# Small constants of a convolution, attention and FFN kernel: VectorE and ScalarE wait for them at their first use instead of ahead of their first instruction

**Profile.** One profiled execution on the slowest core, in us unless ns is written; L12 is line 12 of the kernel. 1 busy time (PEld: TensorE's weight loads), 2 busy tenths in 40 slices (PEclk: granted clock), 3 DMA queues, 4 the chain that ended last, 5 costly groups with the idle time before them and its releaser, 6 DMA issues.

```text
span 1461.4 us, 18661 instructions; the slowest of 8 cores (1438.3 to 1461.4 us)
## 1 busy us (share of the span) xinstructions
PE 1263.0 (86%) x6096; PEld 561.7 (38%) x6096; DVE 858.3 (59%) x1061; ACT 578.0 (40%) x632; POOL 164.0 (11%) x175
## 2 busy tenths in 40 slices
PE   2999999999999999999899666979798899898800
PEld 0444444444444444444344454423233333333300
DVE  4986766666676666666510586023263545567784
ACT  1332333333333333333245232334356667776600
POOL 1000000000000000000000000000402323135365
PEclk9999999999999999999999755989899999999955
DMA  9986777777777777767880691198878982474333
GB/s 273 301 279 196 227 229 233 222 231 231 225 230 230 227 228 231 232 223 232 195 155 0 94 173 23 30 246 256 278 254 142 190 204 68 95 161 140 114 151 137
DMA packets 61934, 277.15 MB, mean 190 GB/s; under 512 B 7104, under 2 KB 7152, under 8 KB 56336
## 3 DMA queue, kind: packets, MB, share of 16 engines
q1 hardware_dynamic: 43264, 201.38, 44.6%
q0 software_dynamic: 18576, 74.59, 24.1%
HBM read 283.28 MB, written 33.55 MB: 217 GB/s over the span
## 4 chain that ended last, share of the span: by engine, by line
PE 74%; DVE 10%; issue 6%; DMA 5%; ACT 4%; DVEq 1%; POOL 0%; SPq 0%; ACTq 0%; POOLq 0%
PE PS L233 44%; PE PS L361 7%; PE PS L256 6%; PE PS L384 5%; PE PS L398 5%; DMA AR<-conv_w 2%; PE PS L316 2%; DVE AR L575 2%; PE PS L337 2%; ACT AR L717 2%; DMA y<-AR 2%; DVE AR L514 1%; DVE AR L518 1%; ACT AR L665 1%; PE PS L286 1%
## 5 line engine op out<-in xcount | busy, mean ns | idle before, releaser
L233 PE MATMUL PS<-AR 128*128 128x512 bf16 x3200 | 693.9, 379 | 37.3 <-DVE AR L448 32.6
L233 PEld LDWEIGHTS PS<-AR 128*128 128x128 bf16 x3200 | 312.6, 98 | 418.2 <-issue 44.4
L639 ACT ACTIVATE AR<-AR 128x1024 bf16<-128x1024 f32 x192 | 202.7, 1056 | 417.6 <-PE PS L233 404.4
L490 DVE TENSOR_TENSOR AR<-AR 128x512 bf16<-128x512 f32 x176 | 121.8, 692 | 145.7 <-PE PS L233 138.6
L717 ACT ACTIVATE AR<-PS 128x1024 bf16<-128x1024 f32 x128 | 124.3, 1021 | 84.0 <-PE PS L384 81.5
L384 PE MATMUL PS<-AR 128*128 128x512 bf16 x512 | 126.8, 388 | 23.9 <-ACT AR L717 17.0
L485 DVE TENSOR_TENSOR AR<-AR 128x512 f32<-128x512 f32 x176 | 121.8, 692 | 40.9 <-DVE AR L491 21.6
L361 PE MATMUL PS<-AR 128*128 128x512 bf16 x512 | 121.1, 391 | 12.6 <-DVE AR L586 10.2
L586 DVE SCALAR_TENSOR_TENSOR AR<-PS,c_projb,AR 128x512 f32<-128x512 f32 x64 | 47.2, 748 | 125.8 <-PE PS L361 86.0
L491 DVE TENSOR_TENSOR AR<-AR 128x512 bf16<-128x512 f32 x176 | 120.4, 684 | 0.0
L398 PE MATMUL PS<-AR 128*128 128x512 bf16 x512 | 116.1, 380 | 1.0 <-issue 1.0
(11 more groups left out here) (84 smaller groups left out, 933.0 us busy)
## 6 DMA issues: line engine op xcount, KB each, us to landing
AR<-conv_w SPq DMA_DIRECT2D x192, 768.0 KB, 5.8
AR<-ffn POOLq DMA_DIRECT2D x23, 1024.0 KB, 26.6
AR<-xeo SPq DMA_DIRECT2D x16, 1026.0 KB, 13.3
AR<-xT SPq DMA_DIRECT2D x32, 512.0 KB
y<-AR SPq DMA_DIRECT2D x32, 512.0 KB
AR<-proj_w POOLq DMA_DIRECT2D x4, 2048.0 KB, 48.1
AR<-wq POOLq DMA_DIRECT2D x1, 2048.0 KB, 25.9
AR<-wk POOLq DMA_DIRECT2D x1, 2048.0 KB, 21.0
```

The lines of the kernel that those rows point to most:

```text
L233: mm = t.matmul(M.bank((c % 2) * 4 + j), u, M.V[:, g * 4 + k, j, :], start=first and not again, stop=(i == LAST[c] and k == 3 and not more))
L490: v.tensor_add(M.Uf[:, i % 2, 2, :], M.tsum, w[:, 2, :])
L639: s.activation(M.Uf[:, i % 2, 0:2, :], M.wstage[:, i % 3, 0:2, :], AF.Identity).then_inc(S['act_u'], 1)
```

**Old kernel.**

| what | before |
|---|---|
| time, median of 3 runs | 1461.1 us (1453.39 to 1465.39) |
| the profiled execution's own time | 1462.93 us |
| its span, slowest core | 1461.4 us (cores 1438.3 to 1461.4) |
| TensorE (PE) busy | 1263.0 us, 86% |
| VectorE (DVE) busy | 858.3 us, 59% |
| ScalarE (ACT) busy | 578.0 us, 40% |
| chain that ended last | PE 74%, DVE 10%, DMA 5% |
| granted TensorE clock, mean of each core | 0.931 to 0.941 |

**Task.**

```python
def attn(inputs, conv_w, conv_b, wq, bq, wk, bk, wv, bv, wo, bo, proj_w, proj_b):
    x = conv1d_same(inputs, conv_w) + conv_b          # 3 taps, 4096 -> 3072
    q, k, v = split(x, 3)                             # 1024 each, blocks of 128 tokens
    qh, kh, vh = q @ wq + bq, k @ wk + bk, v @ wv + bv
    p = softmax(causal(qh * 0.125 @ kh.T))            # 16 heads of 64
    o = (p @ vh) @ wo + bo
    return o @ proj_w + proj_b
x = layernorm(x + attn(x, ...))
x = layernorm(x + unperm(gelu(x[:, perm] @ up) @ down))   # 16 blocks of 256 -> 1024 -> 256
```

**Patch.** The wait of VectorE for all nine constants, with the two small operations that use some of them, moves from ahead of its first instruction to the head of group 16, the first of block c = 2. ScalarE's wait moves from its first group to its first eviction, the one of block c = 0. The transfers themselves and all other work stay.

```diff
 def vector_prog(v, M, S):
-    v.wait_ge(S['ck'], 144)
-    v.tensor_scalar_mul(M.c_bqs[:, :], M.c_bq[:, :], 0.125).then_inc(S['dve_const'], 1)
-    v.tensor_copy(M.c_bvb[:, :], M.c_bv[:, :]).then_inc(S['dve_const'], 1)
     xst = [S[f'xst{n}'] for n in range(5)]
...
     for i, (c, g) in enumerate(GROUPS):
+        if i == 16:
+            v.wait_ge(S['ck'], 144)
+            v.tensor_scalar_mul(M.c_bqs[:, :], M.c_bq[:, :], 0.125).then_inc(S['dve_const'], 1)
+            v.tensor_copy(M.c_bvb[:, :], M.c_bv[:, :]).then_inc(S['dve_const'], 1)
         if c == 0:
             inputs(2 * g)
...
     def half(c):
         s.wait_ge(S['pe_u'], LAST[c] + 1)
+        if c == 0:
+            s.wait_ge(S['ck'], 144)
         if c >= 1:
             s.wait_ge(S['dve_ev'], 2 * c)
...
         if i >= 2:
             s.wait_ge(S['pe_u'], i - 1)
-        if i == 0:
-            s.wait_ge(S['ck'], 144)
         if c < 2:
```

**Effect.** New time over old: 0.9943, so faster.

With the change the kernel takes 0.9943 of its time before, 95% interval 0.9920 to 0.9966. The median is 1458.07 us of 22 runs, beside a median of 1468.94 us of 22 runs of the kernel before in the same comparisons, which is some microseconds over the three runs shown above. The medians count some runs of a slower state, in which cores show a lower granted clock and the time is some per cent longer; the ratio is of fast runs alone and is the better measure. The profiled execution took 1458.22 us, its slowest core 1456.7 us (cores 1439.0 to 1456.7), with granted clocks of 0.930 to 0.938.

The account below looks back on a forecast made before the run. The prediction took the xeo supply to bound the V stage, so a start about 9 us earlier leaves 3 to 5 us, carried to the end by TensorE: 1461.1 less 4, 1457 us, range 1446 to 1466 us.

Parts of the forecast that it names:

- two terms too large that cancelled: First 120 us: first matmul 8 to 10 us earlier, against a lead mostly turned into earlier xeo waits, leaving 3 to 5 us.
- The start: Head of the kernel: VectorE and ScalarE start at 8 to 10 us, first matmul 8 to 10 us earlier, near 19 us.
- The give-back: Stage that builds V: transfers already run while VectorE waits, so an earlier start mostly turns into earlier waits for xeo.
- The sum: Whole kernel: last xeo piece moves up 3 to 5 us, carried to the end; 1461.1 less 4, 1457 us.
- A lead of 9 less 5: Stage that builds V: end about 9 us earlier if nothing else bound, of which 3 to 5 us is left.
- To the end: Behind the V stage: TensorE runs without gaps to the convolution's end at about 750 us and carries the gain on.
- twice as far: Later-start experiment's rival: the end moves about twice as far as the convolution's end, 10 to 16 us longer, ratio 1.007 to 1.011.
- The small operations: VectorE at group 16: two operations, 0.17 us each, fall into a stretch with idle time and cost nothing.
- The way to a slower kernel: Behind 780 us: granted clock 3% lower over 520 us of TensorE work, about 1477 us; slower by over 1% 0.03.

**Why the prediction was right, with two terms too large that cancelled.**

**The main cause.** The kernel took 0.9943 of its time before (interval 0.9920 to 0.9966; in a second timing 0.9979, 0.9949 to 1.0009, which alone would not show a gain) because VectorE builds its first V pieces, the combinations of input tokens that TensorE multiplies, as soon as their data lands by the `xeo` transfers, at 8.5 us, instead of standing until 18.0 us for constants that it does not need there. TensorE's first matmul came 5.9 us earlier on the mean of the cores (27.3 to 21.4 us), and 4.4 us of that reached the projections at the other end of the convolution (729.1 to 724.7 us). With VectorE's part of the change alone, the first matmul came at 21.5 us and the projections at 725.5 us; with ScalarE's part alone they stayed at 27.8 and 729.4 us. So the gain is VectorE's, but for at most the 0.8 us that its part alone leaves.

**The start, oversized.** The prediction had the first matmul 8 to 10 us earlier, near 19 us. It came at 21.6 us on the profiled core, 6.5 us earlier. VectorE did begin in the range that was forecast, 8 to 10 us, at 8.51 us on this core. But the first matmul needs two V pieces, and the second xeo piece stands on the queue behind the first weights: VectorE was done with its first piece at 13.74 us and waited 3.08 us for the second, to 16.82 us. Without that wait the matmul would have come at 18.5 us. The prediction timed the release of the engine and left out the arrival of its second input. The rates of the kernel before would not have foretold the wait: the first xeo piece, the first weights and the second xeo piece, 1026 + 768 + 1026 KB or 2.9 MB, would by an estimate from its 209 and 294 GB/s in the first two stretches of 8 us have been moved by 12 us. With the change the DMA engines had moved about 4.0 MB by 16.82 us (an estimate from the 163, 303 and 329 GB/s of its windows), so over 1 MB of it belonged to transfers issued behind these three, which shared the engines with them.

**The give-back, right in kind and oversized.** The prediction said that the transfers hardly stop while VectorE waits, so that an earlier start turns into earlier waits for xeo. That is what happened: VectorE's waits for xeo behind its first piece rose from 2 to 7 on the profiled core, from 2.6 us to 7.4 us in all. But the mean core lost 2.0 us of its lead by the last pair of groups that build V (5.9 to 3.9 us; 1.1 us in a second profile), where 4 to 6 us had been forecast. With two of three weight rows left out of the transfers behind the first groups, 1282 instead of 1794 KB for each group and nothing else changed, each pair of groups behind the first took 10.83 us on every core and the lead stayed at 5.8 us. So the loss was the supply of transfers, and not the way in which VectorE and TensorE hand over. Why it was smaller than forecast, the rows suggest, and no run separates it: the prediction took the DMA engines for full throughout from two windows, but from 24 to 66 us each core moved 285 to 300 GB/s before and 319 to 327 GB/s with the change. Over 42 us that is about 1.4 MB more, some 4 us of transfer (an estimate), so the earlier start also made the transfers earlier. Nor did five xeo pieces and three weights fill up ahead of the start, as the prediction has it: the queue issued four and three, and the next only at 23.50 us.

**The sum, right.** The prediction had 4 us for the whole, 3 to 5 us at the last xeo piece. On the profiled core that piece was begun 5.6 us earlier (102.79 to 97.23 us), on the mean the last pair came 3.9 us and the projections 4.4 us earlier. The time of 1458.07 us lies 1 us from the forecast of 1457, but that closeness is partly luck: the kernel before, from whose 1461.1 us the forecast was worked out, had a median of 1468.94 us in the same comparisons and 1461.28 us in the second timing. As a ratio the forecast was 0.9973, just above the first interval and inside the second. A lead of 9 less 5 and one of 6 less 2 come to the same; the sum was better than its terms, and that is luck too.

**To the end.** That TensorE carries the gain to the end was right within what can be measured. On the profiled core it was busy all the time from 120 to 700 us, before and with the change. Before, the convolution ended there at 731 us and not at about 750, and the stage is not without gaps to its end: in the last 16 us TensorE stood 4.7 us before and 3.8 us with the change. A start delayed by a wait for the fourth xeo piece moved the first matmul by 9.8 us and the projections by 10.1 us, and the time by 2 to 11 us (ratio 1.0045, interval 1.0013 to 1.0076). That holds one to one and shuts out twice as far. Whether a microsecond or two of the measured gain stands behind the convolution stays open: the first timing's middle, 0.9943, is 8 us, that of the second, 0.9979, is 3 us, and the traces show 4.4 us on the mean core and 6.5 us on the slowest one.

**The small operations and the clock.** The two operations on constants, 0.17 us each, cost nothing in their new place: VectorE stood 4.27 us for TensorE right behind them, and 4.23 us there before. The way to a slower kernel that the prediction named, a granted clock 3% lower behind the convolution, did not come: from 780 to 1430 us the cores' granted clock was 0.87 to 0.88 before and 0.86 to 0.88 after, and over the whole span 0.931 to 0.941 and 0.930 to 0.938.

**What to carry to other kernels.**

A wait at the head of an engine's program is worth moving when the timeline shows the engine standing for something that its first operations don't read; its price is the start of the engine that it feeds, here 5.9 us, and not its own length of 18 us. Look next at what else those first operations need, in the order of the queue, and at the DMA share while the engine stands: with the DMA engines busy meanwhile, a part of the lead was only stored in filled buffers (1 to 2 of 5.9 us here), and with them idle (a share of 0.08, when the start was delayed until the buffers were full) the whole delay was lost. Where two engines have the same early wait, the one whose product arrives last decides; freeing the other alone gave nothing that the traces show.

**What was not expected of the hardware.**

A constant of 4 KB took no less time to land than one of 32 KB, and more than the quickest of the 16 xeo transfers of 1026 KB (6.7 us; their median is 13.3 us). From the DMA issues of the first 36 us of the kernel before (size, us from issue to landing):

```profile
c_ident<-ident POOLq DMA_DIRECT2D x1, 32.0 KB, 6.9
c_bq<-bq POOLq DMA_DIRECT2D x1, 4.0 KB, 7.8
c_projb<-proj_b POOLq DMA_DIRECT2D x1, 16.0 KB, 11.8
```

These are issued by GpSimd on another queue than the 6408 KB that SyncE issues in the first 5 us. The Trainium skill, page "DMA: Bandwidth & Descriptors", section "Issuing engines are not separate DMA queues", says that transfers started by different engines run on the same 16 DMA engines and interleave. The trace agrees as far as it goes: 4 KB took 7.8 us while the DMA engines were busy 0.67 of the first 8 us and 1.03 of the next 8. No run here had the constants alone on them.
